# A state-space scan begun in halves, with GpSimd's and ScalarE's shares set anew

**Profiler page.** The page is one execution under the profiler, slowest core; times in us unless marked ns, Lnnn a source line. Parts: engine busy times, 40 slices in busy tenths (PEclk is TensorE's granted clock), DMA queues, the critical chain, the costliest instruction groups (busy, mean ns, idle before and its releaser), DMA issues.

```text
span 177.9 us, 4272 instructions; the slowest of 8 cores (176.2 to 177.9 us)
## 1 busy us (share of the span) xinstructions
PE 162.9 (92%) x1584; PEld 114.7 (64%) x1584; DVE 126.1 (71%) x274; ACT 110.3 (62%) x267; POOL 68.3 (38%) x108
## 2 busy tenths in 40 slices
PE   7798999497999998899899899999899999999994
PEld 2355376263746664345676467777686989979894
DVE  2593539999999999985569892887028971657362
ACT  2568869999994695202688767595666556215320
POOL 6298167958999968980283000000000000000000
PEclk9999699999999999999999999999999999999999
DMA  3980799722223341056431000000000000000000
GB/s 77 163 224 4 148 300 297 269 85 33 84 100 89 88 116 46 16 106 167 42 89 39 11 13 4 1 4 1 6 4 0 4 3 4 2 14 7 0 0 15
DMA packets 7785, 11.89 MB, mean 67 GB/s; under 512 B 2491, under 2 KB 5077, under 8 KB 7381
## 3 DMA queue, kind: packets, MB, share of 16 engines
q1 hardware_dynamic: 7357, 11.43, 25.4%
q10 hardware_dynamic: 408, 0.20, 0.5%
HBM read 10.46 MB, written 0.16 MB: 60 GB/s over the span
## 4 chain that ended last, share of the span: by engine, by line
PE 49%; issue 9%; ACT 7%; DVE 6%; POOL 4%; POOLq 0%; DVEq 0%; ACTq 0%
PE ps L1921 9%; PE ps L1936 8%; PE ps L1639 5%; PE ps L1842 4%; PE ps L1818 3%; PE ps L1831 3%; ACT hs L971 2%; DVE hs L1155 2%; PE ps L1868 2%; PE ps L1806 1%; POOL wy L646 1%; ACT k_stack L946 1%; PE ps L1880 1%; PE ps L1893 1%; PE ps L1848 1%
## 5 line engine op out<-in xcount | busy, mean ns | idle before, releaser
L1155 DVE TENSOR_TENSOR_SCAN hs<-dA,ps 128x1024 f32<-128x1024 f32 x16 | 36.4, 2278 | 2.2 <-PE ps L1624 2.2
L1639 PE MATMUL ps<-wy,ident 128*128 128x512 f32 x52 | 26.2, 608 | 3.4 <-POOL wy L646 2.1
L841 ACT ACTIVATE dA<-dts,a_neg 128x255 f32<-128x255 f32 x64 | 27.2, 504 | 0.4 <-DVE dts L1140 0.4
L1624 PEld LDWEIGHTS ps<-ident,hs 128*128 128x128 f32 x128 | 14.5, 141 | 8.4 <-issue 4.7
L1283 DVE TENSOR_REDUCE nm<-ps 128x1 f32<-128x384 f32 (+1 forms) x32 | 18.0, 616 | 2.7 <-PE ps L1819 2.7
L1624 PE MATMUL ps<-ident,hs 128*128 128x128 f32 x128 | 16.9, 275 | 2.2 <-ACT hs L829 1.8
L638 POOL TENSOR_TENSOR hs<-uT,bt 128x512 f32<-128x512 f32 x16 | 16.8, 1066 | 5.2 <-DVE uT L1251 5.1
L971 ACT ACTIVATE hs<-ps 128x768 f32<-128x768 f32 (+1 forms) x16 | 14.2, 915 | 5.8 <-PE ps L1834 5.8
L1534 PE MATMUL ps<-busy 128*128 128x512 bf16 x55 | 15.9, 410 | 1.2 <-DVE dA L1113 1.2
L1639 PEld LDWEIGHTS ps<-wy,ident 128*128 128x128 f32 x52 | 8.4, 190 | 12.6 <-POOL wy L646 6.6
L1936 PE MATMUL ps<-w,wy 128*128 128x128 f32 x128 | 16.0, 278 | 0.0
(11 more groups left out here) (269 smaller groups left out, 331.0 us busy)
## 6 DMA issues: line engine op xcount, KB each, us to landing
w<-c_flat SPq DMA_DIRECT2D x16, 256.0 KB, 3.7
w<-in_w SPq DMA_DIRECT2D x1, 2048.0 KB
mats<-in_mats SPq DMA_DIRECT2D x1, 1028.0 KB, 8.1
w<-in_w SPq DMA_DIRECT2D x1, 1024.0 KB
w<-in_w SPq DMA_DIRECT2D x1, 768.0 KB
k_stack<-parts_k SPq DMA_DIRECT2D x6, 64.0 KB
k_stack<-parts_k SPq DMA_DIRECT2D x9, 38.5 KB
x_tok<-in_x SPq DMA_DIRECT2D x2, 128.0 KB, 2.8
```

The lines of the kernel that those rows point to most:

```text
L841: last = nc.scalar.activation(dA[:, order.index((c, p)) % DA_RING, d, n, 1:CH], dts[:, c, d, 1:CH], ACT.Exp, scale=a_neg[:, d, 2 * p + n:2 ...
L1155: scanned.by(nc.vector.tensor_tensor_scan(states, dA[:, k % DA_RING, :, :, :].rearrange("p d n t -> p (d n t)"), driven, 0.0, ALU.mult, AL ...
L1624: last = mm(ps[:, drive_bank(p) + d, at:at + P], scaled(p)[:, t, n, tile(d)], ident[:, :], start=(t == 1 and n == 0), stop=(t == 0 or c == ...
L1639: last = mm(two(ps[:, 5, :]), ident[:, :], wy[:, order.index((c, p)) % W_RING, :, n, :], start=(p == 0 and n == 0), stop=(p == PAIRS - 1 a ...
```

**Starting point.**

| what | before |
|---|---|
| median of 3 runs | 180.0 us |
| the profiled execution | 180.23 us, span 177.9 us (cores 176.2 to 177.9 us) |
| busy: TensorE, VectorE, ScalarE, GpSimd | 162.9, 126.1, 110.3, 68.3 us |
| 16 scans (L1155) | 36.4 us, 2278 ns each |
| 64 decays (L841) | 27.2 us, 504 ns each |
| scaling: ScalarE (L829), GpSimd (L638) | 14.4 us (32), 16.8 us (16) |
| weighing by GpSimd (L646) | 12.6 us (9) |
| filling matmuls (L1534) | 15.9 us (55) |

**Computes.**

```python
xin, z = jnp.split(xz, 2, axis=-1)
xc = _silu(_causal_depthwise_conv(xin.transpose(0, 2, 1), conv_w, conv_b)).transpose(0, 2, 1)
dt, Bm, Cm = jnp.split(jnp.einsum('bld,de->ble', xc, W_xproj), [DT_RANK, DT_RANK + D_STATE], axis=-1)
dt = jax.nn.softplus(jnp.einsum('blr,rd->bld', dt, W_dt) + b_dt)
def step(h, inp):
    dt_t, B_t, C_t, x_t = inp
    dA = jnp.exp(dt_t[..., None] * A)
    dBx = dt_t[..., None] * B_t[:, None, :] * x_t[..., None]
    h = dA * h + dBx
    y_t = jnp.sum(h * C_t[:, None, :], axis=-1)
    return (h, y_t)
y = (ys.transpose(1, 0, 2) + xc * Dp) * _silu(z)
```

**Modification.** Step (0, 0) is done in halves by tile of channels: softplus, dt and u, turning, scaling, driving and scanning each run once for a tile. The scaled input of that step lies in a slot of `wy`. Copies of B, of the low-rank dt and of the turned u move between ScalarE and VectorE. ScalarE takes `z`'s Silu ahead of its copy. The second half of x is loaded from ScalarE's queue. GpSimd weighs the second states of ten steps instead of nine, adds three instead of six, waits in each step for VectorE's weighing of the step before, and carries states two pairs at a time. Its constants for picking, the normalisation and the first key's rest stand at other places. In chunk 2 ScalarE scales both token halves of pairs 2 to 7. Softplus of chunk 2 stands one step later, and the filling matmuls differ in number.

```diff
-        POOL_WEIGHS = {(0, 1), (0, 3), (0, 4), (0, 6), (0, 7), (1, 1), (1, 3), (1, 5), (1, 6)}
-        POOL_ADDS = [(0, 0), (0, 2), (0, 5), (1, 0), (1, 2), (1, 4)]
+        POOL_WEIGHS = {(0, 1), (0, 4), (0, 6), (0, 7), (1, 0), (1, 1), (1, 2), (1, 3), (1, 5), (1, 6)}
+        POOL_ADDS = [(1, 0), (1, 2), (1, 4)]
+        ACT_SCALES = {(1, p) for p in range(2, PAIRS)}
...
-            sp.dma_start(x_tok[:, CT:T, :], xt[:, CT:T, :]).then_inc(x_in[1], 16)
...
+            act.dma_start(x_tok[:, CT:T, :], x.rearrange("(t p) d -> p t d", p=P)[:, CT:T, :]).then_inc(x_in[1], 16)
...
             wide_constants()
-            picks_q()
-            for s in order[0:SCALE_AHEAD]:
+            scale_first(0)
+            scale_first(1)
+            for s in order[1:SCALE_AHEAD]:
                 scale_turned(*s)
-            CARRY_AT = {(0, 3): (0, 1), (0, 4): (2, 3), (0, 5): (4, 5), (0, 6): (6,), (0, 7): (7,)}
+            CARRY_AT = {(0, 4): 0, (0, 5): 2, (0, 6): 4, (0, 7): 6}
             for s in order:
-                for p in CARRY_AT.get(s, ()):
-                    carry_state(p)
-                if nxt(*s, SCALE_AHEAD):
+                if back(*s):
+                    pool.wait_ge(weighed.sem, weighed.at(back(*s)))
+                if s in CARRY_AT:
+                    carry_state(CARRY_AT[s])
+                if back(*s) in POOL_ADDS[1:]:
+                    add_second(*back(*s))
+                if nxt(*s, SCALE_AHEAD) and nxt(*s, SCALE_AHEAD) not in ACT_SCALES:
                     scale_turned(*nxt(*s, SCALE_AHEAD))
...
+                for t in (1, 0) if (c, p) in ACT_SCALES else (1,):
+                    for n in range(2):
+                        last = nc.scalar.activation(scaled(c, p)[:, t, n, :], uT[:, c, t, :], ACT.Copy, scale=bt[:, c, p, t, n:n + 1])
+                scaled_sb[1].by(last, (c, p))
...
             act.wait_ge(pre_ps.sem, pre_ps.at(("z", 1)))
+            silu.by(nc.scalar.activation(sz[:, :, :], ps[:, 4:6, :], ACT.Silu), "z")
             xp_copy(0)
-            silu.by(nc.scalar.activation(sz[:, :, :], ps[:, 4:6, :], ACT.Silu), "z")
             silu_x(1)
             nc.scalar.preload_act_table_set("natural_log_exp_and_others")
-            softplus(0)
-            xp_copy(1)
-            b_copy(0)
+            softplus0(0)
+            softplus0(1)
             act.wait_ge(dconst.sem, dconst.at("a_neg"))
-            decays(*order[0])
-            scale_turned(*order[0])
+            decays_first(0)
+            scale_first(0)
+            decays_first(1)
+            scale_first(1)
+            scale_turned(*order[1])
             decays(*order[1])
...
-            softplus(1)
-            relu_steps()
-            b_copy(1)
             for s in order:
...
+                if s == (0, 0):
+                    softplus1()
+                    relu_steps()
+                if s == (0, 1):
+                    b_copy(1)
...
-            copy_c_rows(0)
-            steps_dt(0)
-            dve.wait_ge(ut_ps.sem, ut_ps.at(0))
-            ut_sb[0].by(nc.vector.tensor_copy(uT[:, 0, :, :].rearrange("p t d -> p (t d)"), ps[:, 7, :]), "ut")
+            b_copy0()
+            first_steps(0)
+            xp_copy1()
+            ut_copy0(0)
+            first_steps(1)
             copy_c_rows(1)
-            scan(*order[0])
-            for s in order:
+            ut_copy0(1)
+            scan_first(0)
+            scan_first(1)
+            weigh(*order[0])
+            scan(*order[1])
+            for s in order[1:]:
...
-            keep_busy(5, 0)
-            turn_u(0)
+            turn_first(0)
+            keep_busy(4, 5)
+            turn_first(1)
+            drive_first(0)
+            keep_busy(3, 5)
+            drive_first(1)
+            keep_busy(2, 5)
+            drive(*order[1])
             project_dt(1)
-            keep_busy(5, 4)
-            drive(*order[0])
             project_b(1)
-            drive(*order[1])
-            keep_busy(4, 7)
             drive(*order[2])
-            keep_busy(6, 7)
+            keep_busy(6, 5)
```

More of the change, by code:

```diff
@@ L319, in decoder_kernel @@
         xp_ps = sig("xp_ps", [(0, "dt"), (0, "c"), (0, "b"), (1, "dt"), (1, "c"), (1, "b")])
-        xp_sb = sig("xp_sb", [(c, "dt") for c in chunks] + [(c, s) for c in chunks for s in ("b0", "b1")])
+        xp_act = sig("xp_act", [(0, "dt"), (1, "b0"), (1, "b1")])
+        xp_dve = sig("xp_dve", [(0, "b0"), (0, "b1"), (1, "dt")])
+        xp_sb = lambda *step: xp_act if step in xp_act.steps else xp_dve
         c_rows_sb = sig("c_rows_sb", chunks)
@@ L323, in decoder_kernel @@
         c_in = [once(f"c_in{k}") for k in range(C_RING)]
-        dt_ps = sig("dt_ps", chunks)
-        soft = sig("soft", [(c, s) for c in chunks for s in ("abs0", "abs1", "exp", "ln")])
-        dt_sb = sig("dt_sb", [(0, s) for s in ("relu0", "relu1", "dt", "u")])
+        dt_ps = sig("dt_ps", [(0, d) for d in range(DT)] + [1])
+        soft = sig("soft", [(0, s, d) for d in range(DT) for s in ("abs", "exp", "ln")] + [(1, s) for s in ("abs0", "abs1", "exp", "ln")])
+        dt_sb = sig("dt_sb", ["relu0", "relu1", "dt0", "u0", "dt1", "u1"])
         relu1 = sig("relu1", range(DT))
         dt1_sb = sig("dt1_sb", ["dt", "u"])
[L329 to L332, removed]
+        ut_ps = sig("ut_ps", [(0, d) for d in range(DT)] + [1])
+        ut_sb = [sig("ut_sb0", ["ut0", "ut"]), sig("ut_sb1", ["ut"])]
+        scaled_sb = [sig("scaled_sb0", ["d0"] + [s for s in order if s not in ACT_SCALES]), sig("scaled_sb1", ["d0"] + order)]
+        drive_ps = sig("drive_ps", ["d0"] + order)
         continued = sig("continued", range(PAIRS))
-        decay = sig("decay", order)
+        decay = sig("decay", ["d0"] + order)
         decay0 = sig("decay0", ["d0"])
-        carry = sig("carry", range(PAIRS))
-        scanned = sig("scanned", order)
+        carry = sig("carry", range(0, PAIRS, 2))
+        scanned = sig("scanned", ["d0"] + order)
         weighed = sig("weighed", order + ["last"])
@@ L650, in add_second @@
                 pool.wait_ge(weighed.sem, weighed.at((c, p)))
+                for of in {(c, 0), (c, p)} & POOL_WEIGHS:
+                    pool.wait_ge(pool_weighed.sem, pool_weighed.at(of))
                 at = POOL_ADDS.index((c, p))
@@ L723, in _ @@
                     weigh_second(*s)
[L724 to L732, removed]
+                if s == (0, 2):
+                    second_dt()
+                if s == (0, 3):
+                    second_u()
+                if s == (1, 1):
                     settle()
@@ L798, in b_copy @@
                 for t in range(CT):
[L799 to L805, removed]
-                for d in range(DT):
[L807 to L811, removed]
+                    xp_act.by(nc.scalar.copy(bt[:, c, :, t, :], ps[:, 6, CH + t * N:CH + (t + 1) * N].rearrange("p (a n) -> p a n", n=2)), (c, f"b{t}"))
@@ new lines, in softplus1 @@
+            def softplus1():
+                act.wait_ge(dt_ps.sem, dt_ps.at(1))
+                act.wait_ge(dt_sb.sem, dt_sb.at("dt1"))
+                for d in range(DT):
+                    soft.by(nc.scalar.activation(spa[:, d, :], ps[:, dt_bank(1, d), chunk(d)], ACT.Abs, bias=col("bdt")[:, d:d + 1]), (1, f"abs{d}"))
+                act.wait_ge(soft.sem, soft.at((1, "abs1")))
+                soft.by(nc.scalar.activation(spa[:, :, :], spa[:, :, :], ACT.Exp, scale=-1.0), (1, "exp"))
+                act.wait_ge(soft.sem, soft.at((1, "exp")))
+                soft.by(nc.scalar.activation(spa[:, :, :], spa[:, :, :], ACT.Ln, bias=1.0), (1, "ln"))
@@ L813, in relu_steps @@
             def relu_steps():
                 for d in range(DT):
-                    relu1.by(nc.scalar.activation(dts[:, 1, d, :], ps[:, 5, chunk(d)], ACT.Relu, bias=col("bdt")[:, d:d + 1]), d)
+                    relu1.by(nc.scalar.activation(dts[:, 1, d, :], ps[:, dt_bank(1, d), chunk(d)], ACT.Relu, bias=col("bdt")[:, d:d + 1]), d)
             def ut_copy1():
@@ L820, in ut_copy1, with scale_first @@
                 ut_sb[1].by(nc.scalar.copy(uT[:, 1, :, :].rearrange("p t d -> p (t d)"), ps[:, 7, :]), "ut")
+            def scale_first(d):
+                act.wait_ge(xp_dve.sem, xp_dve.at((0, "b1")))
+                act.wait_ge(ut_sb[0].sem, ut_sb[0].at("ut" if d else "ut0"))
+                for n in range(2):
+                    last = nc.scalar.activation(scaled(0, 0)[:, 1, n, tile(d)], uT[:, 0, 1, tile(d)], ACT.Copy, scale=bt[:, 0, 0, 1, n:n + 1])
+                scaled_sb[1].by(last, (0, 0) if d else "d0")
             def scale_turned(c, p):
-                act.wait_ge(xp_sb.sem, xp_sb.at((c, "b1")))
+                b_sb = xp_sb(c, "b1")
+                act.wait_ge(b_sb.sem, b_sb.at((c, "b1")))
                 act.wait_ge(ut_sb[c].sem, ut_sb[c].at("ut"))
@@ L1132, in copy_c_rows, with relu0 @@
                 c_rows_sb.by(nc.vector.tensor_copy(c_rows[:, c, :], ps[0:N, x_bank(c) + 1, 0:CH]), c)
[L1134 to L1144, removed]
+            def relu0(d):
```

(50 more changed lines are left out.)

124 lines of the change are left out of this document (81 added, 43 removed).

**Estimate beforehand.** VectorE was taken to bound the kernel from 15 to 80 us. Terms 1.5 - 4.0 - 1.2 = -3.7 us, with 0.4 us left for new waits between engines, gave 176.7 us, range 174.8 to 179.2.

**Outcome.** The kernel now needs 1.2% less time.

The changed kernel takes 178.19 us (median of 4 runs, 177.47 to 178.45) against 180.0 us (179.91 to 180.83) for the kernel before beside it: ratio 0.9883, 95% interval 0.984 to 0.9926, faster by 1.8 us in the medians; the ratio is that of the means. The forecast was 176.7 us.

The account below looks back on a forecast made before the run.

Parts of the forecast that it names:

- The first scan: 4.0 us expected: Start of chunk 1: halves start the first scan near 21.8 us, first weighing ends near 27.4 instead of 31.6; minus 4.0 us.
- ScalarE giving 1.5 us back: Chunk 1: softplus 2 and copies precede pair 4's decays on ScalarE, so the fifth scan waits about 1.5 us.
- Weighing, minus 1.2 us expected: VectorE's weighings: GpSimd's work runs beside the 2.27 us scans, one more half taken off VectorE; minus 1.2 us.
- Chunk 2 at 0: Six pairs cost ScalarE 5.4 us more scaling, mostly paid by its 3.96 us idle before packing and further gaps; 0.
- The rival of a ScalarE-bound chunk 2: ScalarE bounds chunk 2, keeps its wait before packing, last scan starts 0.7 us later: 180.7 us; chance of slower 0.14.
- TensorE at 0: TensorE sums three more second halves of chunk 1, has fewer filling matmuls, and is not last there; 0.

Follow-up runs that it names:

- the beginning alone: Against the changed kernel: halves, copies, table load and fewer filling matmuls kept, GpSimd's and ScalarE's shares and GpSimd's order as before; 180.45 us, ratio 1.0047 to before.
- the shares alone: Against the kernel before: its beginning in full tiles kept, GpSimd's and ScalarE's work as after the change; 180.61 us, ratio 1.0035.
- the beginning and chunk 1's shares: Against the earlier beginning with old shares: VectorE weighs both states of pair 3, GpSimd adds no second states in chunk 1; 179.31 us, ratio 0.9942 to before.

**Why the kernel got 1.8 us faster and not 3.3.**

The forecast was 176.7 us, range 174.8 to 179.2; measured were 178.19. Direction and range hold, the gain was put at nearly twice its size, and four of the terms were wrong. That the range holds is in part luck: 1.5 us of loss expected from ScalarE did not come, while 2.3 us between the first and the last scan, which no term held, did; and 0.6 us of the gain is TensorE's clock, which was not in the sum either.

**The main cause.** The stage of the scans, which VectorE's chain of scans and weighings bounds, begins earlier. Each core counted from its first convolution (median core), the first scan starts 3.6 us earlier. Of this 1.4 us are gone at the third scan and 1.0 us more at the last one, where weighings last longer beside GpSimd's instructions; 1.3 us are left there and 1.4 at the end of the kernel. That so much is left needs GpSimd's work set anew: with the earlier beginning and GpSimd's and ScalarE's old work the kernel took 180.45 us (ratio 1.0047), with the new work and the old beginning 180.61 us (1.0035), with both 178.19 (0.9883). Two moves of GpSimd's work account for most of it. Taking one weighing and the additions off it in chunk 1, with the beginning, gave 179.31 us (0.9942) and 0.5 us between the third and the last scan. Making its constants for picking queries later gave 0.65 us at the first scan (13.79 to 13.14 us from the first convolution), since they lay on VectorE's first u, which took 1.14 us beside them and 0.48 without; in the run that showed this the 0.65 us were lost again, to a wait of TensorE for GpSimd.

**The first scan: 4.0 us expected, 2.3 measured at the third.** The first half scan was forecast at 21.8 us and started at 21.65 on the core looked at, and the first weighing's end was put 5.6 us behind it, as far as before. But the same work up to the third scan takes 6.89 us instead of 5.53. The second half scan waits 0.78 us for TensorE to drive its tile, two halves take 2.44 us where a whole scan takes 2.27, and the first weighing takes 1.43 instead of 1.20. So the overlap of scanning one tile with driving the next was put too high. And the core read was a disturbed one: TensorE's clock had fallen to half near 18 us there, which put its old first scan 1.1 us late. Nor do the halves have the whole of the earlier start. 1.1 us of the 3.6 are there before any step in halves: ScalarE's load of its Silu table, 1.28 us long, moved to where ScalarE had waited, and five filling matmuls are left out. Another 1.4 us come up to the first u, and 1.0 us from u to the first scan, 4.69 us to 3.69.

**ScalarE giving 1.5 us back: 0 measured.** The fifth scan was to wait for its decays. VectorE waits for nothing from 26.33 us to its last weighing. What held the fifth scan was the weighing ahead of it, 2.05 us instead of 1.19.

**Weighing, minus 1.2 us expected: plus 1.0 measured between the third and the last scan.** This is the step that failed most. Ten pairs shared instead of nine were counted, and GpSimd's work was believed to lie beside the scans once it waited for the weighings. But the sum of dt fell on pair 2's weighing (2.05 us for 1.19), GpSimd's own late weighing on pair 7's (1.74 for 0.68 without it), and pair 3 went from half to whole (0.66 to 1.31 us); GpSimd's waits start its work, they do not end it within 2.27 us. Moving the sum of dt and some constants elsewhere brought the two to 1.19 and 0.68 us, the last scan 0.7 us forward and the median core's span from 175.3 to 174.55. Taking the waits away cost nothing: 177.84 us, within the error of the change, and the median span fell to 174.8. The last three weighings did get 0.83 us shorter, of which 0.15 us arrive, since TensorE's last sums start with the first of them and take 3.7 us.

**Chunk 2 at 0: about right.** Six pairs more on ScalarE delayed no scan. The rival of a ScalarE-bound chunk 2, 180.7 us, did not come: its last decays ended at 69.47 us, 2.8 us ahead of the last scan. Its gap before the packing did shrink, from 3.96 to 1.34 us.

**TensorE at 0: two terms were missing.** Its additional sums delayed nothing that shows. But five of the filling matmuls that the change leaves out stood ahead of the projection of x. Without them alone the kernel before took 179.44 us against 180.39 (ratio 0.9958, 0.9926 to 0.999), with the first scan 0.3 us earlier; that is within the 1.1 us above. And TensorE's clock was in the 180.0 us: of 328 core records in 41 executions of the kernel before, 138 had a mean granted clock under 0.995; of 32 after the change none, and none of 64 with the two variations of it (two of GpSimd's works moved, the waits taken away). Over these executions the median core went from 176.6 to 175.3 us and the slowest core of an execution from 177.6 to 175.7. So about 1.3 us of the gain is the kernel's own on every core, and some 0.6 us is that no core falls behind any more. Not every fall costs: two cores granted 0.72 from 34 to 40 us ended as early as undisturbed ones, two granted the same from 16 to 22 us ended 1.0 us later.

**What stays open.** Why the clock no longer falls. With the beginning alone 29 of 48 records were under 0.995, with the shares alone 16 of 80, with the beginning and three of GpSimd's works moved 24 of 32, with the beginning and chunk 1's shares 5 of 80, with the whole change 0 of 32. The five filling matmuls do not bring the falls: without them 34 of 72 records were under 0.995, beside 46 of 104 with them. The earlier table load, the order of ScalarE's copies and the halves were only run together, so what each is worth is read from the timelines and not shown by a run.

**What to carry to other kernels.**

When two engines stand in each other's way, the work of the one that is not the bound is no free work: take its late pieces one by one and ask which instruction of the bounding engine they will lie on once that engine runs earlier. Judge an earlier start at a point behind equal work, and expect it to be lost unless the helpers are relieved too; two changes that each lose can gain together. Before taking a baseline row from the slowest core, read the clock and the span of all cores, and count times from an event that all of them share.

**What was not expected of the hardware.**

- A weighing on VectorE that starts during a GpSimd instruction reading SBUF is not slowed in proportion but put off to its end: 1.19 us became 2.05 and 0.66 became 1.74, to within 0.12 us of GpSimd's end plus the duration alone. The other way round GpSimd waits: a product that takes 1.27 us took 2.15 when it started 0.17 us behind a weighing that kept its 1.20. A small instruction waits likewise: a carry that takes 0.21 us took 1.29 beside VectorE's weighing of pair 5. Its start is stamped 0.03 us ahead of that weighing's (43.83 and 43.86 us), so from starts this close the trace does not tell which of the two will wait.
- TensorE's granted clock fell to 0.50 (1.2 GHz) for about 2 us on two of eight cores although TensorE had not paused since 15.50 us on the one looked at, and the same groups of matmuls took 1.84 us instead of 1.08.
- Overlaps removed need not make a kernel faster: with three of them moved away the beginning alone took 181.64 us (ratio 1.0107) and had taken 180.45 (1.0047), since TensorE then waited for GpSimd's late weighing.
